# Own rows, turned weights and x2 asked for one slot ahead, and normed rows stored last, on SyncE's list

## The chip, the cores and the metric

The kernel runs on one core of a Trainium2 chip. The metric is the device time of one launch in microseconds (us). TensorE (PE), VectorE (DVE), ScalarE (ACT), GpSimd (POOL) and SyncE (SP) each work through their own list of instructions in order; they meet only at semaphores. SP computes nothing here: its list is DMA transfers and the waits in front of them.

## The reference

The input x is 8 graphs of 2048 rows with 256 channels, and adj holds 8 adjacency matrices of 2048 x 2048. First a graph layer: each row is normalised, takes the channelwise maximum over its first 25 neighbours' normalised rows, and goes through one matmul. Then a token mixer: each row gets 8 x 64 softmax weights, the rows of a graph are summed under these weights into 64 tokens per head, the tokens go through a small bidirectional state-space model, and come back to the rows through the same weights.

```python
def gnn(A, X, W, b):                       # X is layernorm(x)
    scores = where(A != 0, -arange(N), -inf)
    vals, idx = top_k(scores, 25)          # the first 25 neighbours
    feats = where(vals > -inf, X[idx], -inf)
    agg = feats.max(axis=2)
    agg = where(degree <= 25, maximum(agg, 0), agg)
    return relu(concat([X, agg]) @ W + b)

def ffn(x, ...):                           # x is layernorm(x2)
    fx = (x @ W_fx.T + b_fx)               # 8 heads of 64
    xm = (x @ W_x.T + b_x)
    sw = softmax((xm @ W_slice.T + b_slice) / temp)      # 8 x 64 weights a row
    st = einsum('bhnc,bhng->bhgc', fx, sw) / (sw.sum(2) + 1e-5)
    ot = _hydra(st, ...)                   # the state-space model over 64 tokens
    out = einsum('bhgc,bhng->bhnc', ot, sw)
    return out @ out_w.T + out_b

x2 = x + gnn(adj, layernorm(x), ...)
return x2 + ffn(layernorm(x2), ...)
```

## The kernel before

A tile is 128 rows; there are 16 tiles to a graph (called a batch) and 128 in all. The program treats one tile in one **slot**, n = 0 to 127, and two slots are one call of `pair`. Every engine has its own `pair` and its own order of work in it; the loops `over_batches` and `over_batches_by_table` call them in the same order on all engines.

What happens to tile n, with the line of the profile in brackets:

- POOL gathers 24 neighbours' rows for each row of the tile, 24 indirect DMAs (L585), from a table of normalised rows in DRAM. There are two buffers, so the gathers of tile n may start when DVE has reduced tile n-2.
- DVE reduces the gathered rows to their maximum (L770) and joins to it the 25th neighbour, which PE picked by matmuls with 0/1 matrices in the slot before (L1196); the result is agg_f (L774).
- PE turns the tile's own normalised rows (L1232), which SP loaded from the table (L456). Then it finishes an older tile, m = n - 26: it multiplies that tile's turned weights sw_cur by the batch's mix matrix (L1161), and DVE adds x2_back and puts the sum in out_t (L741). Only then, in PE's list, comes the turning of agg_f (L1244), and after it the graph layer's matmul (L1249), the sums of the tile before, the logits (L1268), the picks for tile n+1 (L1196) and the packing of mask bits for tile n+5 (L1171).
- ACT copies the turned rows (L1041), takes the exponentials of tile n-1 (L1007), normalises x2 (L964 to L971), keeps the turned weights of tile n-1 and stores them (L1018, L1022), makes the mask of tile n+5 from the adjacency rows (L998, L1001), and normalises one tile of the next batch's x (`normalise1`, L977 to L990).
- DVE after agg_f: the sum for the finished tile, the head maxima, the keys and the first half of the top-32 search for tile n+4, softmax weights, x2 (L800), the selector for the next picks, the second half of the search, the indices, and then the next reduce.

SP's list in a slot, before: own rows of tile n (L456); turned weights and x2 of tile n-26 (L440, L443); x of tile n+1 (L465); x for `normalise1` (L476); then it waits for `normalise1` and stores the normed rows (L482); then the stores of x2 (L485) and of the finished tile (L447), and the adjacency rows of tile n+6 (L491).

The work is not the same in all slots. Batch 0 finishes no tiles (finishing starts at tile 26), the last batch normalises none, and the first ten slots of batches 1 to 7 are **mixing** slots, in which the state-space model's steps lie between the others on PE, DVE and ACT. In slots 12 and 13 of a batch (`prepare == 2`) two tiles are normalised instead of one, so that slots 14 and 15 normalise none. From slot 122 on (`CATCH_UP`) three tiles are finished in each slot, and a tail after slot 127 runs the last mixing and the last 16 tiles.

Of the kernel before, what the change touches and what calls it, by code (L numbers as in the profile page):

```python
# [26 lines left out]
P = 128  # L27
# [9 lines left out]
PAIRS = TILES // 2  # L37
# [9 lines left out]
LAG = TILES + 2 * MIX_PAIRS  # L47
CHUNK = 4
CATCH_UP = TOTAL - 6
# [3 lines left out]
def adj_ffn(nc, x, adj, gnn_w, gnn_b, wfx_t, b_fx, w_x, b_x, wslice_t, b_slice, temperature,  # L53
# [5 lines left out]
    tables = [nc.dram_tensor(f"normed_table{j}", (ROWS, C), F32, kind="Internal").ap() for j in range(2)]  # L59
# [3 lines left out]
    with ExitStack() as ctx:  # L63
# [71 lines left out]
        xn_t = sb("xn_t", [P, 2, C])  # L135
# [19 lines left out]
        ln_out = sb("ln_out", [P, 2, C])  # L155
# [52 lines left out]
        xn_landed = [sem(f"xn_landed{s}") for s in range(2)]  # L208
        lnx_landed = [sem(f"lnx_landed{s}") for s in range(2)]
        table_stored = [sem(f"table_stored{s}") for s in range(2)]  # L210
# [26 lines left out]
        normed_ready = sem("normed_ready")  # L237
# [3 lines left out]
        xn_free = sem("xn_free")  # L241
# [58 lines left out]
        def exists(m):  # L300

            return not isinstance(m, int) or 0 <= m < TOTAL

        def pairs(eng, b, start, pair, *flags):

            if start < PAIRS - 3:
                with eng.Fori(start, PAIRS - 2) as i:
                    pair(b, i, 1, *flags)  # L310
            else:
                pair(b, start, 1, *flags)
            pair(b, PAIRS - 2, 2, *flags)
            pair(b, PAIRS - 1, 0, *flags)
# [15 lines left out]
            for i in range(PAIRS):  # L330
                pair(B - 1, i, 0, True, i < MIX_PAIRS)

        def over_batches_by_table(eng, pair):


            pair(0, 0, 1, False, 0)
            pairs(eng, 0, 1, pair, False, 0)
            with eng.Fori(0, MIX_PAIRS) as i:
                pair(1, i, 1, False, 1)
            pairs(eng, 1, MIX_PAIRS, pair, True, 1)  # L340
            with eng.Fori(0, (B - 4) // 2) as j:
                for own in range(2):
                    pairs(eng, 2 * j + 2 + own, 0, pair, True, own)
            pairs(eng, B - 2, 0, pair, True, 0)
            with eng.Fori(0, PAIRS - 3) as i:
                pair(B - 1, i, 0, True, 1)
            for i in range(PAIRS - 3, PAIRS):
                pair(B - 1, i, 0, True, 1)
# [12 lines left out]
        def to_normalise(p, s, prepare):  # L361

            if prepare == 2:
                return [(slot, p + PAIRS + s) for slot in range(2)]
            return [(s, p + PAIRS)] if prepare else []
# [3 lines left out]
        def _(sp):  # L369
# [56 lines left out]
            for m in range(3, 6):  # L426
                load_adjacency(m)
            sp.wait_ge(first_table_stored, 16 * TILES // CHUNK)

            def load_picks(table):  # L430
                sp.dma_start(pick_table[:, :, :], table[0:N, :].rearrange("(p m) c -> p m c", m=TILES)
# [4 lines left out]
            def load_to_finish(m, s, loads):  # L436

                sp.wait_ge(final_psum, m + 1)
                sp.wait_ge(swt_stored[s], 16 * loads + 16)
                sp.dma_start(sw_cur[:, s, :], turned[bass.ds(m * P, P), :]).then_inc(swcur_landed[s], 16)  # L440
                sp.wait_ge(out_ready, m + 1)
                sp.wait_ge(x2_stored[s], 16 * loads + 16)
                sp.dma_start(x2_back[:, s, :], x2_rows[bass.ds(m * P, P), :]).then_inc(x2_landed[s], 16)  # L443

            def store_finished(m, s):
                sp.wait_ge(out_ready, m + 3)
                sp.dma_start(out_rows[bass.ds(m * P, P), :], out_t[:, s, :]).then_inc(out_stored[s], 16)  # L447

            def pair(b, i, prepare, finish, own):
                p = b * PAIRS + i  # L450
                for s in range(2):
                    n = 2 * p + s

                    sp.wait_ge(xn_free, n + 1)
                    sp.wait_ge(table_stored[s], 16 * (p + 2))
                    sp.dma_start(xn_t[:, s, :], tables[own][bass.ds((2 * i + s) * P, P), :]).then_inc(xn_landed[s], 16)  # L456
                    ending = to_finish(n, p, s) if finish else []
                    for j, (m, slot, q) in enumerate(ending):
                        if j >= 2:
                            store_finished(m - 2, slot)  # L460
                        load_to_finish(m, slot, q + 1)
                    if exists(n + 1):

                        sp.wait_ge(x_free, n + 1)
                        sp.dma_start(x_t[:, 1 - s, :], x_rows[bass.ds((n + 1) * P, P), :]  # L465
                                     ).then_inc(x_landed[1 - s], 16)
                    if isinstance(i, int) and i == PAIRS - 1 and s == 1 and exists(n + 1):

                        for slot in range(2):
                            sp.wait_ge(table_stored[slot], 16 * (PAIRS * (b + 2) + 1))  # L470
                        sp.wait_ge(picks_psum, n + 1)
                        load_picks(tables[1 - own])
                    for slot, q in to_normalise(p, s, prepare):

                        sp.wait_ge(normed_ready, 2 * q + slot - 1)
                        sp.dma_start(ln_x[:, slot, :], x_rows[bass.ds((2 * q + slot) * P, P), :]  # L476
                                     ).then_inc(lnx_landed[slot], 16)
                    for slot, q in to_normalise(p, s, prepare):

                        row = (2 * i + s if prepare == 1 else 2 * (i + s) + slot) * P  # L480
                        sp.wait_ge(normed_ready, 2 * q + slot + 1)
                        sp.dma_start(tables[1 - own][bass.ds(row, P), :], ln_out[:, slot, :]  # L482
                                     ).then_inc(table_stored[slot], 16)
                    sp.wait_ge(x2_ready, n + 1)
                    sp.dma_start(x2_rows[bass.ds(n * P, P), :], x2[:, s, :]).then_inc(x2_stored[s], 16)  # L485
                    for m, slot, q in ending[-2:]:
                        store_finished(m, slot)
                    if exists(n + 6):

                        sp.wait_ge(adj_used, n + 6)  # L490
                        sp.dma_start(adj_t[:, :], adj_rows[bass.ds((n + 6) * P, P), :]).then_inc(adj_landed, 16)  # L491

            over_batches_by_table(sp, pair)
            sp.wait_ge(gather_free, TOTAL + 2)
            for s in range(2):
                sp.wait_ge(swt_stored[s], 16 * (TOTAL // 2 + 1))
# [464 lines left out]
        def _(act):  # L961
# [49 lines left out]
            def keep_turned(m, s, q):  # L1011

                act.wait_ge(swt_stored[s], 16 * (q + 1))
                act.wait_ge(norm_used, m + 1)
                act.wait_ge(swt_psum, m + 1)
                for k in range(4):
                    cols = slice(k * P, (k + 1) * P)
                    last = nc.scalar.activation(swt_out[:, s, cols], bank[3][:, cols], ACT.Copy,  # L1018
                                                accum_out=norm_part[:, s, k:k + 1])
                last.then_inc(swt_kept, 1)  # L1020
                act.wait_ge(swt_kept, m + 3)
                act.dma_start(turned[bass.ds(m * P, P), :], swt_out[:, s, :]).then_inc(swt_stored[s], 16)  # L1022
# [13 lines left out]
            def pair(b, i, prepare, finish, mixing):  # L1036
                p = b * PAIRS + i
                for s in range(2):
                    n = 2 * p + s
                    act.wait_ge(h_psum, n + 1)  # L1040
                    nc.scalar.activation(h_t[:, :, :], bank[3][:, :].rearrange("p (m c) -> p m c", m=4), ACT.Copy  # L1041
                                         ).then_inc(h_ready, 1)
                    if mixing:
                        mix_steps(b, i, s, 0)
                    if exists(n - 1):
                        exponentials(n - 1)
                    if mixing:
                        mix_steps(b, i, s, 1)
                    act.wait_ge(ln2_var_ready, n + 1)
                    normalise(xn2[:, s, :], x2[:, s, :], mv2, rstd2, xn2_ready)  # L1050
                    act.wait_ge(xn2t_psum, n + 1)
                    nc.scalar.activation(xn2_t[:, :, :], bank[4][:, C:2 * C].rearrange("p (m c) -> p m c", m=2),  # L1052
                                         ACT.Copy).then_inc(xn2t_ready, 1)
                    if exists(n - 1):
                        keep_turned(n - 1, 1 - s, p - 1 + s)
                    if exists(n + 5):
                        make_mask(n + 5)
                    for slot, q in to_normalise(p, s, prepare):
                        normalise1(2 * q + slot, slot, q)
                    if mixing:  # L1060
                        mix_steps(b, i, s, 2)

# [383 lines left out]
```

## Time and profile before

| what | us |
|---|---|
| median of 3 runs | 4601.22 |
| the three runs | 4585.13, 4601.22, 4615.76 |
| profiled execution, whole | 4622.79 |
| its span, first to last instruction | 4621.0 |
| granted TensorE clock over it | 0.822 of full speed |

The profiled execution is one more run of the same program with the profiler on. A slot takes some 30 us in the first and in the last batch and some 37 us between. Busy time counts instructions that compute or transfer on an engine; the time that POOL takes between two gathers is listed as idle with the releaser "issue", which means that the profile shows nothing it waited for.

### The profile page before, as it was taken

How to read it: one execution, taken by the hardware profiler on the slowest of the kernel's cores; microseconds unless marked ns; L12 is line 12 of the kernel's file. 1: busy time of each engine (PE TensorE's matmuls, PEld its weight loads, DVE VectorE, ACT ScalarE, POOL GpSimd, SP SyncE). 2: the span in 40 equal slices, each digit the busy share in tenths (PEclk: the TensorE clock that was granted, in tenths of full speed). 3: DMA queues.
4: the chain of work that ended last, by engine and by line, in shares of the span. 5: the costliest groups of instructions: out<-in, count | busy, mean ns of one | idle time of the engine just before them, and what ended most of it. 6: DMA issues, size and time to landing. Idle time of an engine off the chain costs nothing.

```text
span 4621.0 us, 48900 instructions
## 1 busy us (share of the span) xinstructions
PE 3272.3 (71%) x11984; PEld 2139.4 (46%) x11984; DVE 3238.2 (70%) x5658; ACT 1853.8 (40%) x5388; POOL 2942.3 (64%) x3125
## 2 busy tenths in 40 slices
PE   3676677667776677766776666766767667688877
PEld 2444444444444444443444444444444444455555
DVE  6877767667766676766766676766777667788762
ACT  3444444344433444334433343433444334443320
POOL 6777776676655666556665566656667556677740
PEclk7888777788878888888877887878888788898996
DMA  7555554455544555445554455544555445555542
GB/s 237 177 167 172 190 160 145 149 166 195 163 136 147 165 195 156 131 138 178 175 160 137 145 161 189 168 136 146 162 192 172 138 145 160 190 187 167 188 138 79
DMA packets 338202, 751.13 MB, mean 163 GB/s; under 512 B 71372, under 2 KB 187600, under 8 KB 320529
## 3 DMA queue, kind: packets, MB, share of 16 engines
q0 software_dynamic: 147456, 402.85, 29.3%
q1 hardware_dynamic: 171408, 307.80, 19.2%
q10 hardware_dynamic: 19072, 37.50, 2.3%
q8 instruction: 100, 1.64, 0.1%
q14 instruction: 166, 1.35, 0.1%
HBM read 663.98 MB, written 83.89 MB: 162 GB/s over the span
## 4 chain that ended last, share of the span: by engine, by line
PE 29%; ACT 21%; DMA 15%; DVE 11%; issue 6%; ACTq 6%; DVEq 6%; SPq 5%; POOL 0%; POOLq 0%
ACT sb_mask L998 9%; DMA sb_sw_cur<-turned_weights 8%; PE bank L1161 7%; DMA sb_xn_t<-normed_table 6%; ACTq L978 5%; PE bank L1181 4%; DVEq L772 3%; PE bank L1249 3%; ACT sb_swt_out L1018 3%; DVE sb_top_keys L609 1%; DVE sb_keys L614 1%; ACT sb_ln_out L990 1%; PE bank L1178 1%; ACT sb_ln_out L981 1%; PE bank L1329 1%
## 5 line engine op out<-in xcount | busy, mean ns | idle before, releaser
L585 POOL DMA_INDIRECT sb_gathered<-normed_table,sb_indices x3072 | 2930.4, 954 | 1520.9 <-issue 975.1
L770 DVE TENSOR_REDUCE sb_agg_f<-sb_gathered 128x256 f32<-128x6144 f32 x128 | 1372.1, 10719 | 0.2
L1196 PE MATMUL bank<-sb_pick_table,sb_pick_sel 128*128 128x256 f32 x4096 | 923.7, 384 | 3.4 <-DMA sb_pick_table<-normed_table 3.4
L1196 PEld LDWEIGHTS bank<-sb_pick_table,sb_pick_sel 128*128 128x128 f32 x4096 | 771.5, 191 | 201.6 <-issue 97.1
L1041 ACT ACTIVATE sb_h_t<-bank 128x512 f32<-128x512 f32 x128 | 76.5, 597 | 1628.5 <-PE bank L1244 1620.6
L1232 PE MATMUL bank<-sb_ident,sb_xn_t 128*128 128x128 f32 x256 | 78.1, 404 | 815.2 <-DMA sb_xn_t<-normed_table 806.7
L741 DVE TENSOR_TENSOR sb_out_t<-sb_x_back,bank 128x256 f32<-128x256 f32 x112 | 47.1, 420 | 761.5 <-PE bank L1161 761.5
L998 ACT ACTIVATE sb_mask<-sb_adj_t 128x2048 bf16<-128x2048 int32 x128 | 505.8, 3952 | 111.8 <-ACT sb_swt_out L1018 79.0
L1232 PEld LDWEIGHTS bank<-sb_ident,sb_xn_t 128*128 128x128 f32 x256 | 34.8, 189 | 850.4 <-issue 514.0
L1249 PE MATMUL bank<-sb_gnn_w,sb_h_t 128*128 128x256 f32 x1024 | 337.5, 486 | 87.9 <-ACT sb_h_t L1041 87.9
L1161 PE MATMUL bank<-sb_mix,sb_sw_cur 128*128 128x256 f32 x896 | 354.0, 564 | 48.6 <-DMA sb_sw_cur<-turned_weights 37.9
L1007 ACT ACTIVATE sb_expo<-bank,sb_head_neg 128x64 f32<-128x64 f32 x1024 | 305.1, 327 | 91.5 <-DVE sb_head_neg L745 90.1
L1181 PE MATMUL bank<-sb_sw,sb_xn 128*128 128x512 f32 x512 | 323.4, 767 | 0.0
L1249 PEld LDWEIGHTS bank<-sb_gnn_w,sb_h_t 128*128 128x128 f32 x1024 | 234.9, 241 | 166.3 <-ACT sb_h_t L1041 128.3
L1161 PEld LDWEIGHTS bank<-sb_mix,sb_sw_cur 128*128 128x128 f32 x896 | 244.9, 287 | 133.2 <-issue 61.9
L1268 PE MATMUL bank<-sb_wlog,sb_xn_t 128*128 128x512 f32 x512 | 256.2, 623 | 60.6 <-ACT sb_xn_t L1052 60.6
L649 DVE TENSOR_TENSOR sb_pick_sel<-bank,sb_pick_id 128x2048 f32<-128x2048 f32 x128 | 293.3, 2292 | 3.0 <-PE bank L1188 2.7
L1001 ACT ACTIVATE sb_mask<-sb_mask 128x2048 bf16<-128x2048 bf16 x128 | 244.6, 1911 | 10.3
L609 DVE MAX8 sb_top_keys<-sb_keys 128x8 f32<-128x256 f32 x512 | 219.0, 428 | 40.6 <-issue 0.9
L1007 ACT ACTIVATION_READ_ACCUMULATOR sb_expo<-bank,sb_head_neg 128x1 f32 x1024 | 225.3, 220 | 0.0
L964 ACT ACTIVATE sb_rstd<-sb_mv,sb_eps_col 128x1 f32<-128x1 f32 x128 | 37.7, 294 | 404.8 <-DVE sb_mv L805 398.1
L1171 PE MATMUL bank<-sb_mask,sb_pack 128*128 128x256 bf16 x1024 | 136.1, 277 | 58.8 <-ACT sb_mask L1001 58.8
(207 smaller groups left out, 4230.5 us busy)
## 6 DMA issues: line engine op xcount, KB each, us to landing
sb_adj_t<-in_adj SPq DMA_DIRECT2D x128, 1024.0 KB, 5.9
sb_gathered<-normed_table,sb_indices POOLq DMA_INDIRECT x3072
turned_weights<-sb_swt_out ACTq DMA_DIRECT2D x128, 256.0 KB, 2.4
sb_sw_cur<-turned_weights SPq DMA_DIRECT2D x112, 256.0 KB, 5.6
sb_x_t<-in_x SPq DMA_DIRECT2D x128, 128.0 KB, 5.6
sb_pick_table<-normed_table SPq DMA_DIRECT2D x8, 2048.0 KB, 9.4
sb_xn_t<-normed_table SPq DMA_DIRECT2D x128, 128.0 KB, 5.6
x_rows<-sb_x SPq DMA_DIRECT2D x128, 128.0 KB, 1.9
```

What stands on the lines that cost most here:

```text
L585: pool.indirect_dma_start(out=gathered[:, s, k * C:(k + 1) * C], out_offset=None, in_=tables[own], in_offset=bass.IndirectOffsetOnAxis(ap= ...
L609: v.max(best[:, 8 * r:8 * r + 8], values[:, 0:reach[r]])
L649: v.tensor_tensor(pick_sel[:, :, :], bank[7][:, 0:P].unsqueeze(1).to_broadcast([P, TILES, P]), pick_id[:, :].unsqueeze(2).to_broadcast([P, ...
L770: v.tensor_reduce(agg_f[:, :], gathered[:, s, :].rearrange("p (k c) -> p c k", k=GATHERS), AX_X, ALU.max).then_inc(gather_free, 1)
L998: nc.scalar.activation(mask[:, :, :], adj_t[:, :].rearrange("p (g e) -> p e g", e=SEG), ACT.Sign).then_inc(adj_used, 1)
L1001: nc.scalar.activation(mask[:, :, :], mask[:, :, :], ACT.Square).then_inc(masked, 1)
L1007: last = nc.scalar.activation(expo[:, cols], bank[5][:, cols], ACT.Exp, bias=head_neg[:, h:h + 1], accum_out=head_sum[:, h:h + 1])
L1161: last = mm(bank[7][:, 0:C], sw_cur[:, s, k * P:(k + 1) * P], mix[:, k, :], start=(k == 0), stop=(k == 3))
L1181: mm(bank[k][:, :], xn2[:, s, k * P:(k + 1) * P], sw[:, :], start=False, stop=False, skip_group_check=True)
L1196: last = mm(bank[4][:, C:2 * C], pick_sel[:, j, :], pick_table[:, j, :], start=(j == 0), stop=(j == TILES - 1))
L1249: mm(bank[4][:, 0:C], h_t[:, k, :], wg[:, k, :], start=(k == 0), stop=False)
L1268: mm(bank[5][:, :], xn2_t[:, k, :], wlog[:, k, :], start=(k == 0), stop=False)
```

## The change

SP's list is rewritten, and ACT's changes in slots 12 and 13 of each batch but the last; the lists of PE, DVE and POOL are the same, instruction by instruction and wait by wait.

- The own rows of tile n+1 are loaded in slot n, into the other of the two buffers. Tile 0's are loaded before the loops.
- The turned weights and the x2 of the tile that slot n+1 finishes are loaded in slot n (up to slot 121; from slot 122 on the second and third tile of a slot are loaded in the slot, as before). Tile 0's are loaded by the callback `first_finish`.
- The store of the normed rows moves from before the stores of x2 to the end of the slot (`store_normed`): after the adjacency load where one tile is normalised, before it where two are.
- Where two tiles are normalised, ACT does both before `make_mask` instead of after it.

```diff
+            sp.dma_start(xn_t[:, 0, :], tables[0][0:P, :]).then_inc(xn_landed[0], 16)
...
+            def store_normed(i, s, p, prepare, own):
+
+                for slot, q in to_normalise(p, s, prepare):
+                    row = (2 * i + s if prepare == 1 else 2 * (i + s) + slot) * P
+                    sp.wait_ge(normed_ready, 2 * q + slot + 1)
+                    sp.dma_start(tables[1 - own][bass.ds(row, P), :], ln_out[:, slot, :]
+                                 ).then_inc(table_stored[slot], 16)
...
-                    sp.wait_ge(xn_free, n + 1)
-                    sp.wait_ge(table_stored[s], 16 * (p + 2))
-                    sp.dma_start(xn_t[:, s, :], tables[own][bass.ds((2 * i + s) * P, P), :]).then_inc(xn_landed[s], 16)
+                    if exists(n + 1):
+                        ends = isinstance(i, int) and i == PAIRS - 1 and s == 1
+                        table, row = (tables[1 - own], 0) if ends else (tables[own], (2 * i + s + 1) * P)
+                        sp.wait_ge(xn_free, n + 2)
+                        sp.wait_ge(table_stored[1 - s], 16 * (p + s + 2))
+                        sp.dma_start(xn_t[:, 1 - s, :], table[bass.ds(row, P), :]).then_inc(xn_landed[1 - s], 16)
                     ending = to_finish(n, p, s) if finish else []
-                    for j, (m, slot, q) in enumerate(ending):
-                        if j >= 2:
-                            store_finished(m - 2, slot)
-                        load_to_finish(m, slot, q + 1)
+                    if isinstance(n, int) and n >= CATCH_UP:
+                        for j, (m, slot, q) in enumerate(ending):
+                            if j >= 2:
+                                store_finished(m - 2, slot)
+                            if n > CATCH_UP or j > 0:
+                                load_to_finish(m, slot, q + 1)
+                    elif finish:
+                        load_to_finish(n + 1 - LAG, 1 - s, p + s - LAG // 2 + 1)
...
-                    for slot, q in to_normalise(p, s, prepare):
-
-                        row = (2 * i + s if prepare == 1 else 2 * (i + s) + slot) * P
-                        sp.wait_ge(normed_ready, 2 * q + slot + 1)
-                        sp.dma_start(tables[1 - own][bass.ds(row, P), :], ln_out[:, slot, :]
-                                     ).then_inc(table_stored[slot], 16)
                     sp.wait_ge(x2_ready, n + 1)
                     sp.dma_start(x2_rows[bass.ds(n * P, P), :], x2[:, s, :]).then_inc(x2_stored[s], 16)
                     for m, slot, q in ending[-2:]:
                         store_finished(m, slot)
+                    if prepare == 2:
+                        store_normed(i, s, p, prepare, own)
                     if exists(n + 6):
 
                         sp.wait_ge(adj_used, n + 6)
                         sp.dma_start(adj_t[:, :], adj_rows[bass.ds((n + 6) * P, P), :]).then_inc(adj_landed, 16)
-
-            over_batches_by_table(sp, pair)
+                    if prepare == 1:
+                        store_normed(i, s, p, prepare, own)
+
+            over_batches_by_table(sp, pair, lambda: load_to_finish(0, 0, 1))
...
+                    if prepare == 2:
+                        for slot, q in to_normalise(p, s, prepare):
+                            normalise1(2 * q + slot, slot, q)
                     if exists(n + 5):
                         make_mask(n + 5)
-                    for slot, q in to_normalise(p, s, prepare):
-                        normalise1(2 * q + slot, slot, q)
+                    if prepare == 1:
+                        for slot, q in to_normalise(p, s, prepare):
+                            normalise1(2 * q + slot, slot, q)
```

SP's list in a slot that finishes a tile and normalises one (the tail of one slot and the head of the next), before. Names: xn_t are the own rows, sw_cur the turned weights, x_back the x2 that comes back, ln_x and ln_out the rows that `normalise1` reads and writes, x_rows the x2 in DRAM.

```order
L476 DMA sb_ln_x<-in_x 128x256 [waits normed_ready]
L482 DMA normed_table<-sb_ln_out 128x256 [waits normed_ready]
L485 DMA x_rows<-sb_x 128x256 [waits x2_ready]
L447 DMA out_x<-sb_out_t 128x256 [waits out_ready]
L491 DMA sb_adj_t<-in_adj 128x2048 [waits adj_used]
L456 DMA sb_xn_t<-normed_table 128x256 [waits table_stored1,xn_free]
L440 DMA sb_sw_cur<-turned_weights 128x512 [waits swt_stored1,final_psum]
L443 DMA sb_x_back<-x_rows 128x256 [waits x2_stored1,out_ready]
```

The same place in the changed kernel:

```order
L494 DMA sb_ln_x<-in_x 128x256 [waits normed_ready]
L497 DMA x_rows<-sb_x 128x256 [waits x2_ready]
L458 DMA out_x<-sb_out_t 128x256 [waits out_ready]
L505 DMA sb_adj_t<-in_adj 128x2048 [waits adj_used]
L453 DMA normed_table<-sb_ln_out 128x256 [waits normed_ready]
L470 DMA sb_xn_t<-normed_table 128x256 [waits table_stored0,xn_free]
L443 DMA sb_sw_cur<-turned_weights 128x512 [waits swt_stored0,final_psum]
L446 DMA sb_x_back<-x_rows 128x256 [waits x2_stored0,out_ready]
```

The store of the normed rows went from ahead of the three other stores and loads to behind them, and the three loads behind it are now those of the slot after (table_stored0 for table_stored1 shows the other buffer).

ACT's list in slot 12 of batch 0, where two tiles are normalised, from the store of the turned weights on, before:

```order
L1022 DMA turned_weights<-sb_swt_out 128x512 [waits swt_kept]
L998 ACTIVATE sb_mask<-sb_adj_t 128x2048 [waits bits_psum,adj_landed]
L1001 ACTIVATE sb_mask<-sb_mask 128x2048
L977 ACTIVATE sb_ln_out,sb_moments<-sb_ln_x 128x256 [waits lnx_landed0,table_stored0]
L979 ACTIVATE sb_moments<-sb_moments 128x1
```

The same slot in the changed kernel, from the second of the two normalisations to the first instruction of the next slot:

```order
L993 ACTIVATE sb_ln_out,sb_moments<-sb_ln_x 128x256 [waits lnx_landed1,table_stored1]
L995 ACTIVATE sb_moments<-sb_moments 128x1
L997 ACTIVATE sb_ln_out,sb_moments<-sb_ln_x,sb_moments 128x256
L1000 ACTIVATE sb_rstd<-sb_moments,sb_eps_col 128x1
L1002 ACTIVATE sb_rstd<-sb_rstd 128x1
L1004 ACTIVATE sb_rstd<-sb_moments,sb_rstd 128x1
L1006 ACTIVATE sb_ln_out<-sb_ln_x,sb_rstd 128x256
L1014 ACTIVATE sb_mask<-sb_adj_t 128x2048 [waits bits_psum,adj_landed]
L1017 ACTIVATE sb_mask<-sb_mask 128x2048
L1057 ACTIVATE sb_h_t<-bank 128x512 [waits h_psum]
```

The mask was made ahead of both normalisations; now its two instructions stand behind the last instruction of the second one. In the other slots nothing moves on ACT.

## Rows read from the trace of the kernel before

**Rows 1.** The page's first section: engine, busy us (share of span), instructions.

```profile
PE 3272.3 (71%) x11984; PEld 2139.4 (46%) x11984; DVE 3238.2 (70%) x5658; ACT 1853.8 (40%) x5388; POOL 2942.3 (64%) x3125
```

**Rows 2.** Waits, whole span: instruction <- releaser: us in total, times, longest.

```profile
POOL sb_gathered L585 <- issue: 975.1, 2986, 19.1
PE bank L1232 <- DMA sb_xn_t<-normed_table: 806.7, 116, 11.5
DVE sb_out_t L741 <- PE bank L1161: 761.5, 98, 15.5
POOL sb_gathered L585 <- DVE sb_agg_f L770: 505.8, 74, 21.6
```

**Rows 3.** Waits of SP's own queue, whole span, same columns.

```profile
SPq L482 <- ACT sb_ln_out L990: 3063.7, 112, 40.4
```

**Rows 4.** Timeline at slots 67 and 68: start, us, engine, line, x count [idle <- releaser].

```profile
2424.29 0.40 ACT L977 ACTIVATE sb_ln_out<-sb_ln_x 128x256 f32<-128x256 f32 x1
...
2426.80 0.60 ACT L990 ACTIVATE sb_ln_out<-sb_ln_x,sb_rstd 128x256 f32<-128x256 f32 x1
...
2427.42 0.36 SPq L482 DMA_DIRECT2D normed_table<-sb_ln_out  x1
...
2429.01 0.35 SPq L491 DMA_DIRECT2D sb_adj_t<-in_adj  x1
2430.12 0.36 SPq L456 DMA_DIRECT2D sb_xn_t<-normed_table  x1
...
2431.59 0.48 DVE L774 SCALAR_TENSOR_TENSOR sb_agg_f<-sb_agg_f,sb_floor,bank 128x256 f32<-128x256 f32 x1 [0.18 <-issue]
...
2434.60 0.69 PE L1232 MATMUL bank<-sb_ident,sb_xn_t 128*128 128x128 f32 x2 [6.81 <-DMA sb_xn_t<-normed_table]
2435.28 3.78 PE L1161 MATMUL bank<-sb_mix,sb_sw_cur 128*128 128x256 f32 x8
2438.86 0.49 PE L1244 MATMUL bank<-sb_ident,sb_agg_f 128*128 128x128 f32 x2
2439.10 0.42 DVE L741 TENSOR_TENSOR sb_out_t<-sb_x_back,bank 128x256 f32<-128x256 f32 x1 [7.04 <-PE bank L1161]
```

**Rows 5.** Lines L585 and L770: count, ns min/median/max, first to last start.

```profile
L585 POOL DMA_INDIRECT sb_gathered<-normed_table,sb_indices x3072: 940/946/1467, 32.0 to 4463.3; - x192
...
L770 DVE TENSOR_REDUCE sb_agg_f<-sb_gathered x128: 10503/10717/10890, 84.6 to 4474.0; 128x256 f32<-128x6144 f32 x128
```

**Rows 6.** Four stretches: us, busy by engine PE to POOL, PEclk, DMA share, GB/s.

```profile
96.10:578.30 482.20, 337.86 (x1183) 220.57 (x1182) 381.05 (x671) 234.78 (x680) 365.48 (x384) 0.82 0.54 174
2276.10:2663.80 387.70, 277.17 (x1003) 180.96 (x1003) 261.14 (x455) 144.52 (x429) 235.56 (x249) 0.79 0.47 149
2663.80:2867.80 204.00, 136.87 (x494) 89.99 (x493) 141.92 (x249) 92.34 (x264) 130.31 (x138) 0.84 0.55 175
4009.60:4313.00 303.40, 251.75 (x1003) 163.88 (x1003) 259.10 (x454) 123.85 (x348) 228.85 (x240) 0.89 0.57 184
```

**Rows 7.** POOL's waits from 4009.6 to 4313.0 (slots 113 to 122).

```profile
POOL sb_gathered L585 <- DVE sb_agg_f L770: 6.3, 6, 4.7
```

**Rows 8.** A DVE wait from 2276.1 to 2663.8 (ten mixing slots of batch 4).

```profile
DVE sb_out_t L741 <- PE bank L1161: 89.3, 10, 14.8
```

**Rows 9.** The same from 2663.8 to 2867.8 (the other six slots).

```profile
DVE sb_out_t L741 <- PE bank L1161: 49.2, 6, 12.9
```

**Rows 10.** DVE waits from 96.1 to 578.3 (slots 2 to 17).

```profile
DVE sb_head_rec L750 <- ACT sb_expo L1007: 37.1, 13, 5.9
DVE sb_x L800 <- PE bank L1250: 19.3, 15, 1.7
```

**Rows 11.** Timeline at slots 80 and 81, columns as in Rows 4.

```profile
2878.50 0.48 DVE L774 SCALAR_TENSOR_TENSOR sb_agg_f<-sb_agg_f,sb_floor,bank 128x256 f32<-128x256 f32 x1 [0.18 <-issue]
...
2879.03 0.69 PE L1244 MATMUL bank<-sb_ident,sb_agg_f 128*128 128x128 f32 x2 [1.28 <-DVE sb_agg_f L774]
...
2893.37 10.80 DVE L770 TENSOR_REDUCE sb_agg_f<-sb_gathered 128x256 f32<-128x6144 f32 x1
```

More of the change, by code:

```diff
@@ L331, in over_batches, with over_batches_by_table @@
                 pair(B - 1, i, 0, True, i < MIX_PAIRS)
-        def over_batches_by_table(eng, pair):
+        def over_batches_by_table(eng, pair, first_finish=None):
             pair(0, 0, 1, False, 0)
@@ L339, in over_batches_by_table @@
                 pair(1, i, 1, False, 1)
+            if first_finish:
+                first_finish()
             pairs(eng, 1, MIX_PAIRS, pair, True, 1)
```

## The prediction

> **What bounds the kernel now.** Begin with the busy shares [rows 1]: PE 71%, DVE 70%, POOL 64%. None is full, so the waits must say who holds whom. Over the whole span [rows 2] PE waits 806.7 us, 116 times, for a slot's own rows, and DVE waits 761.5 us, 98 times, for the finished tile's matmuls that stand right behind the turning of those rows in PE's list. POOL waits 505.8 us for DVE to free a gather buffer. SP's own queue [rows 3] waits 3063.7 us in 112 slots for ACT's normalised rows, and the next slot's own rows are queued behind that wait.
>
> The timeline of one slot shows the loop [rows 4]. ACT ends its normalisation at 2427.40. SP stores the rows at 2427.42, issues three more transfers and asks for the own rows at 2430.12. PE turns them at 2434.60, finishes the old tile from 2435.28 for 3.78 us and turns agg_f at 2438.86. But agg_f had been ready since 2431.59 + 0.48 = 2432.07. So the slot lost 6.8 us, and DVE, which comes to the finished tile's sum right after agg_f, sat idle for 7.04 us.
>
> What would be next without that? POOL. Its 3,072 gathers take 0.954 us each, but 975.1 us of idle time lie between them with nothing waited for [rows 2], 0.3 us a gather: 2942.3 + 975.1 = 3917 us, 85% of the span. Two stretches run at this pace now [rows 6]. From 96.1 to 578.3 there are 384 gathers in 482.2 us, 1.2557 us each, 30.14 us a slot. From 4009.6 there are 240 in 303.4 us, 1.2642 each, or 1.2575 without the 1.6 us of DVE waits that fall inside (6.3 less the 4.7 just ahead of its first gather) [rows 7]. The first is batch 0, which finishes no tile; the second is the last batch, which normalises none, so that SP isn't held back there. Batch 4 in between takes 387.7 us for its ten mixing slots and 204.0 for the other six: 591.7 against 16 x 30.14 = 482.
>
> **The change, part by part.** *Own rows, turned weights and x2 a slot ahead.* Transfer counts stay the same. SP still comes to the head of its list after ACT's normalised rows, at about 2427.8 in the slot shown, but what it asks for then is used a slot later. The old price from request to use was 2434.60 - 2430.12 = 4.5 us [rows 4]; it now has some 30 us of cover. Should that cover go, the cost is the 806.7 us that stands in rows 2, no more.
>
> *What the slot becomes.* PE turns the own rows and finishes the old tile during DVE's reduce, 0.69 + 3.78 us inside 10.7 [rows 4, 5], and waits for agg_f instead of being waited for. Slot 80 ran like that by chance [rows 11]: agg_f at 2878.50, PE on it 0.53 us later, the next reduce at 2893.37. Reduce and all, from agg_f to the next agg_f that is about 14.9 + 10.8 = 25.7 us, under POOL's 30.14.
>
> For the mixing slots I take DVE's wait out of the stretch: (387.7 - 89.3) / 10 = 29.8 us a slot [rows 6, 8]; for the others (204.0 - 49.2) / 6 = 25.8 [rows 6, 9]. Both lie under POOL's pace, so POOL binds everywhere, and its two buffers let single long mixing slots through: after the gathers of one tile are in, the next but one can start as soon as a reduce of 10.7 us is done, which leaves some 17 us of the 30.14 as slack.
>
> *Normed rows stored last.* The store still goes at ACT's end, 2427.4; the x2, output and adjacency transfers go up to 5 us earlier. Its readers are POOL and SP in the next batch, two slots or more away: nothing on the path.
>
> *Two normalisations ahead of the mask.* In slots 12 and 13 of batches 0 to 6 the mask comes two normalisations later, 2 x (2427.40 - 2424.29) = 6.2 us [rows 4], and with it PE's packing, behind which the next own rows and the next finished tile are queued. Price: 0 if POOL's slack hides it, 14 x 6.2 = 87 us if it doesn't. DVE's 25.8 against 30.14 leaves 4.3 us a slot and the buffers 17 more; I take 0.
>
> *More waits on SP.* Each extra wait names work of the slot before and is met when SP arrives; its cost, a few instructions on a queue that waits 3063.7 us, I put at nothing.
>
> **The sum.** Up to the third slot's first gather, at 96.1 [rows 6], nothing changes. The remaining 126 x 24 = 3,024 gathers put the last one's start at 96.1 + 3,023 x 1.2557 = 3892 us. From there to the end it was 4621.0 - 4463.3 = 157.7 us [rows 5]. DVE began the last reduce at 4474.0, 9.8 us after the last gather's end; some of that was lag, so 0 to 9.8 us may go, and I take 5. That is 3892 + 158 - 5 = 4045 us of span, plus the 1.8 us around it (4622.79 - 4621.0): 4047. With 1.2642 a gather it would be 4078 without the 5 us. I add 3 us for a stray wait and predict **4050 us**. The three runs of before lie 0.15 to 0.8% below the profiled one (median 0.5%). Whether that is the profile's load or chance the rows don't tell, so I leave the forecast and let the low end take 0.8% of 4042: about 4010.
>
> **A rule weighed.** POOL is the bound here by busy time plus 0.3 us behind every gather. The Trainium skill (Perfetto Trace Analysis, Identifying the Most-Contended Engine) ranks vector, scalar and GpSimd engines by occupancy and has you optimise the highest first. By that, POOL with 64% stands behind DVE, and the next floor would be DVE's work, not POOL's. It becomes rival three.
>
> **Rivals.**
>
> *One: DVE waits for something else in the mixing slots.* With the finished tile out of the way, DVE could meet the exponentials or the graph matmul too early, as in batch 0, where it waits 37.1 + 19.3 = 56.4 us in 16 slots, 3.5 a slot [rows 10]. Then mixing slots take 33.3 and others 29.3 us, 509 a batch against 482; six batches are 162 us more, 4210 us. Against it: in batch 0 PE was late with agg_f because of the own rows, which is what goes away; slot 80 shows no such loss [rows 11].
>
> *Two, slower than before: PE's clock.* PE would wait for agg_f in every slot. In the mixing slots it is busy 277.17 us in ten slots at a granted 0.79 of full speed [rows 6]. If waiting brought the clock down, 27.7 x 0.79 / c us a slot exceeds the present 37 us (591.7 / 16) below c = 0.59, and the kernel is slower; at 0.5, the lower level (1.2 of 2.4 GHz), 43.8 us a slot or some 128 x 6.8 = 870 us more than 4600, near 5470. Against it: the last batch, where POOL sets the pace, had 0.89, and batch 0 had 0.82.
>
> *Three, faster than forecast: POOL's gaps close.* If the 0.3 us behind a gather were not POOL's own, DVE's 29.8 and 25.8 us, 453 a batch, would bind: 6 x 29 us less, about 3880. Against it: the gaps stand in 2,986 places with no releaser, in slots where POOL has nothing to wait for too. That is the case of the page's ranking, and the trace speaks against it.
>
> *Four: the wait only moves.* SP might reach its requests so late that they still arrive after agg_f. It would have to be over 20 us later than in rows 4. Price: no change, 4600.
>
> **Chances.** Forecast 0.74, rival one 0.16, two 0.03, three 0.03, four 0.04. I count over 1% as a change, about what a measurement of this kernel can tell: faster 0.93, same 0.04, slower 0.03. The forecast's own range is 4010 to 4090 (4078 and a few long slots). Rival one reaches from there to 4210, and the unhidden mask would add 87 to 4050, 4137. I set 4010 to 4200, which leaves out rivals two, three and four and the worst of one.
>
> **What would show it.** Right: PE's wait for own rows falls from 806.7 us to a few tens, and DVE's on the finished tile with it; POOL's waits for DVE fall from 505.8 us to under 50; every batch takes 482 to 490 us; DVE now waits for gathers. Wrong: POOL still waits hundreds of us for DVE (rival one, with the exponentials or the graph matmul as releaser), a granted clock under 0.7 (two), gathers closer than 1.25 us (three), or own rows still among PE's top waits (four). The mask's step shows as long slots 12 and 13.

## The result and the profile after

The changed kernel takes **4054.41 us** (median of four runs, 4052.58 to 4059.34) against 4594.82 us (four runs of before, taken with them, 4585.13 to 4615.76): a ratio of 0.882, 95% interval 0.8786 to 0.8854. The forecast was 4050 in a range of 4010 to 4200. The profiled execution took 4053.48 us, with a span of 4051.7.

The page's first section answers to [rows 1]. The same work fills more of a shorter span; POOL's 73% are now busy time at its own full pace.

```profile
PE 3170.1 (78%) x11984; PEld 2095.3 (52%) x11984; DVE 3228.0 (80%) x5658; ACT 1847.4 (46%) x5388; POOL 2944.5 (73%) x3125
```

The waits over the whole span, as in [rows 2], lines renumbered (L1264 turns agg_f, L757 sums the finished tile, L656 makes the indices as soon as the gathers have landed):

```profile
POOL sb_gathered L601 <- issue: 950.7, 3059, 19.1
PE bank L1264 <- DVE sb_agg_f L790: 382.9, 86, 11.5
DVE sb_indices L656 <- DMA sb_gathered<-normed_table,sb_indices: 318.5, 74, 8.7
DVE sb_out_t L757 <- PE bank L1181: 64.2, 28, 4.6
POOL sb_gathered L601 <- DVE sb_agg_f L786: 6.0, 13, 2.3
```

PE's 806.7 us for own rows are gone; it waits for agg_f instead. DVE's wait on the finished tile fell from 761.5 to 64.2 us, and DVE now waits for gathers. POOL, which waited 505.8 us for DVE, waits 6.0. The chain of work that ended last, followed back from the end, says the same by engine. First before, where POOL's share rounds to nothing, then after:

```profile
PE 29%; ACT 21%; DMA 15%; DVE 11%; issue 6%; ACTq 6%; DVEq 6%; SPq 5%; POOL 0%; POOLq 0%
```

```profile
POOL 46%; issue 17%; PE 12%; DVE 12%; DVEq 9%; DMA 2%; ACT 1%; SPq 1%; POOLq 0%; ACTq 0%
```

SP's queue, as in [rows 3]. Its wait for the normed rows is 515.9 us where it was 3063.7, because SP has already waited for x2 and for the mask on the way there; behind all three it now has a slot in hand.

```profile
SPq L497 <- DVE sb_x L816: 1456.6, 128, 22.8
SPq L505 <- ACT sb_mask L1014: 1153.5, 122, 18.3
SPq L453 <- ACT sb_ln_out L1006: 515.9, 112, 9.2
```

The slot of [rows 4] in the changed kernel (timeline, same columns):

```profile
2118.81 0.35 SPq L505 DMA_DIRECT2D sb_adj_t<-in_adj  x1
...
2123.04 0.60 ACT L1006 ACTIVATE sb_ln_out<-sb_ln_x,sb_rstd 128x256 f32<-128x256 f32 x1
...
2123.66 0.33 SPq L453 DMA_DIRECT2D normed_table<-sb_ln_out  x1
...
2123.91 0.38 PE L1252 MATMUL bank<-sb_ident,sb_xn_t 128*128 128x128 f32 x2
2124.13 1.89 PE L1181 MATMUL bank<-sb_mix,sb_sw_cur 128*128 128x256 f32 x8
2124.98 0.36 SPq L470 DMA_DIRECT2D sb_xn_t<-normed_table  x1
...
2131.46 0.48 DVE L790 SCALAR_TENSOR_TENSOR sb_agg_f<-sb_agg_f,sb_floor,bank 128x256 f32<-128x256 f32 x1 [0.18 <-issue]
2131.85 0.41 DVE L757 TENSOR_TENSOR sb_out_t<-sb_x_back,bank 128x256 f32<-128x256 f32 x1
2131.99 0.69 PE L1264 MATMUL bank<-sb_ident,sb_agg_f 128*128 128x128 f32 x2 [5.97 <-DVE sb_agg_f L790]
```

PE turns the own rows a microsecond before SP asks for the next ones, has the old tile done 6 us before agg_f, and turns agg_f 0.05 us after it is ready (2131.46 + 0.48 = 2131.94). The old tile's matmuls take 1.89 us here and took 3.78 in [rows 4]. The granted clock makes that difference. It was 0.50 over the matmuls of [rows 4], the lower level (1.2 GHz), after PE had been idle for 6.81 us; here, with PE busy for the 6.5 us up to them, it is 1.00 (2.4 GHz). The two stretches, before and after, in the columns of [rows 6]:

```profile
2434.60:2439.10 4.50, 4.50 (x12) 3.27 (x12) 0.00 (x0) 0.00 (x0) 3.45 (x4) 0.50 0.64 210
```

```profile
2124.13:2126.02 1.89, 1.89 (x10) 1.33 (x8) 1.89 (x1) 1.66 (x6) 1.58 (x2) 1.00 0.66 182
```

PE's idle time now lies behind these matmuls, ahead of agg_f. Over the span the old tiles' matmuls take 231.0 us instead of 354.0, and the graph layer's, which follow agg_f, 391.4 instead of 337.5.

Four stretches against [rows 6], same columns:

```profile
94.50:577.40 482.90, 344.09 (x1188) 223.44 (x1188) 378.65 (x671) 235.64 (x681) 365.92 (x385) 0.81 0.54 174
2001.80:2306.40 304.60, 252.35 (x1002) 166.52 (x1001) 260.70 (x456) 144.21 (x428) 231.02 (x242) 0.88 0.59 188
2306.40:2486.60 180.20, 140.26 (x494) 93.35 (x493) 140.98 (x248) 91.51 (x264) 136.63 (x144) 0.82 0.62 201
3449.30:3752.20 302.90, 247.74 (x990) 164.57 (x989) 255.39 (x441) 116.85 (x342) 229.74 (x240) 0.86 0.55 179
```

And the gather line's instructions over the span, in the columns of [rows 5]:

```profile
L601 POOL DMA_INDIRECT sb_gathered<-normed_table,sb_indices x3072: 942/946/1454, 32.0 to 3901.2; - x192
```

Batch 4, the second and third row, takes 304.6 + 180.2 = 484.8 us where it took 591.7. From the first gather of a batch to the first of the next, batches 0 to 6 take 483.0 to 485.1 us each. The outer two stretches are unchanged to 0.7 us (482.9 against 482.2, 302.9 against 303.4). The granted clock in batch 4's mixing slots went from 0.79 to 0.88.

### The profile page after: what moved, and what is told of

The parts are those of the page before. It is cut to its first block, busy times and chain, and to the rows that moved or that the text cites. A ratio compares the mean times of both kernels' runs of the same rounds, so it can differ in the third digit from the quotient of the medians.

```text
span 4051.7 us, 48982 instructions
## 1 busy us (share of the span) xinstructions
PE 3170.1 (78%) x11984; PEld 2095.3 (52%) x11984; DVE 3228.0 (80%) x5658; ACT 1847.4 (46%) x5388; POOL 2944.5 (73%) x3125
## 4 chain that ended last, share of the span: by engine, by line
POOL 46%; issue 17%; PE 12%; DVE 12%; DVEq 9%; DMA 2%; ACT 1%; SPq 1%; POOLq 0%; ACTq 0%
POOL sb_gathered L601 46%; DVEq L788 7%; DVE sb_agg_f L786 2%; PE bank L1216 2%; DVE sb_pick_sel L665 2%; PE bank L1349 1%; DMA sb_gathered<-normed_table,sb_indices 1%; DVE sb_top_keys L625 1%; PE bank L1201 1%; DVE sb_keys L630 1%; PE bank L1181 1%; DVE sb_shared L889 1%; PE bank L1430 1%; PE bank L1288 1%; PE bank L1269 1%
## 5 line engine op out<-in xcount | busy, mean ns | idle before, releaser
L601 POOL DMA_INDIRECT sb_gathered<-normed_table,sb_indices x3072 | 2932.6, 955 | 956.6 <-issue 950.7
L1269 PE MATMUL bank<-sb_gnn_w,sb_h_t 128*128 128x256 f32 x1024 | 391.4, 549 | 87.8 <-ACT sb_h_t L1057 87.8
L1264 PE MATMUL bank<-sb_ident,sb_agg_f 128*128 128x128 f32 x256 | 68.2, 357 | 383.0 <-DVE sb_agg_f L790 382.9
L1269 PEld LDWEIGHTS bank<-sb_gnn_w,sb_h_t 128*128 128x128 f32 x1024 | 268.4, 275 | 176.7 <-ACT sb_h_t L1057 126.9
L656 DVE TENSOR_SCALAR sb_indices<-sb_first 128x24 uint32<-128x24 f32 x128 | 27.6, 215 | 324.6 <-DMA sb_gathered<-normed_table,sb_indices 318.5
L1264 PEld LDWEIGHTS bank<-sb_ident,sb_agg_f 128*128 128x128 f32 x256 | 32.3, 169 | 425.4 <-DVE sb_agg_f L790 418.5
L1181 PE MATMUL bank<-sb_mix,sb_sw_cur 128*128 128x256 f32 x896 | 231.0, 404 | 21.8 <-DMA sb_sw_cur<-turned_weights 10.6
L1191 PE MATMUL bank<-sb_mask,sb_pack 128*128 128x256 bf16 x1024 | 145.5, 290 | 105.8 <-ACT sb_mask L1017 99.1
L1181 PEld LDWEIGHTS bank<-sb_mix,sb_sw_cur 128*128 128x128 f32 x896 | 173.2, 204 | 49.0 <-issue 27.9
```

Of the source, the lines that this page charges most:

```text
L601: pool.indirect_dma_start(out=gathered[:, s, k * C:(k + 1) * C], out_offset=None, in_=tables[own], in_offset=bass.IndirectOffsetOnAxis(ap= ...
L1181: last = mm(bank[7][:, 0:C], sw_cur[:, s, k * P:(k + 1) * P], mix[:, k, :], start=(k == 0), stop=(k == 3))
L1269: mm(bank[4][:, 0:C], h_t[:, k, :], wg[:, k, :], start=(k == 0), stop=False)
```

## The experiments

All times are medians; ratios are to the kernel before, run beside it on the same chip. The kernel before took 4594.82 us beside the changed kernel, 4600.44 beside the first four experiments, 4609.85 beside the runs with 23 gathers and with a longer normalisation, and 4609.79 beside the last two kinds (adjacency, 20 gathers); so some 10 to 15 us between kernels of different groups say nothing. "Late store" below is the changed place of the normed rows' store.

**Own rows alone a slot ahead** (the finished tile's two transfers are asked for in their own slot again).

```diff
-                    if isinstance(n, int) and n >= CATCH_UP:
...
-                    elif finish:
-                        load_to_finish(n + 1 - LAG, 1 - s, p + s - LAG // 2 + 1)
+                    for j, (m, slot, q) in enumerate(ending):
+                        if j >= 2:
+                            store_finished(m - 2, slot)
+                        load_to_finish(m, slot, q + 1)
...
```

> The changed kernel, but the turned weights and x2 of the finished tile are again asked for in the slot that uses them; own rows stay a slot ahead, normed rows stay stored last. Theory (a slot needs both transfers early, because the finished tile stands between the own rows and agg_f on TensorE): the weights are asked for at about 2428.7 in the slot of rows 4 instead of 2430.85 and need some 5 us, so TensorE ends the finished tile only 1 to 2 us earlier than before; 94 slots, 90 to 190 us: 4400 to 4510 us, and TensorE's top transfer wait is the one for sw_cur. Rival (only the own rows matter, the weights arrive in time anyway): 4050 to 4080 us.

Measured: 4279.97 us, ratio 0.9285 (0.9233 to 0.9338), faster than both numbers expected of the theory, and far from the rival's. TensorE now waits 349.0 us for sw_cur:

```profile
PE bank L1177 <- DMA sb_sw_cur<-turned_weights: 349.0, 98, 5.6
```

**Weights and x2 alone a slot ahead** (own rows in their own slot).

```diff
...
-                    if exists(n + 1):
...
-                        sp.dma_start(xn_t[:, 1 - s, :], table[bass.ds(row, P), :]).then_inc(xn_landed[1 - s], 16)
+                    sp.wait_ge(xn_free, n + 1)
+                    sp.wait_ge(table_stored[s], 16 * (p + 2))
+                    sp.dma_start(xn_t[:, s, :], tables[own][bass.ds((2 * i + s) * P, P), :]).then_inc(xn_landed[s], 16)
```

> The changed kernel, but the own rows are again asked for in the slot that uses them; weights and x2 stay a slot ahead, normed rows stay stored last. Theory: the own rows are asked for right behind the normed rows' store, 2.3 us earlier than before (three transfers no longer between), and still arrive after agg_f: 2.3 us in 94 slots, 4340 to 4440 us, with TensorE's wait for own rows still over 400 us. Rival (only the weights matter): 4050 to 4080 us.

Measured: 4168.11 us, ratio 0.9035 (0.8972 to 0.9097), again better than expected, and not the rival's. The wait for own rows is 333.9 us, not "over 400":

```profile
PE bank L1248 <- DMA sb_xn_t<-normed_table: 333.9, 115, 5.6
```

**Everything a slot ahead, but the store in its old place** (and ACT's old order in slots 12 and 13).

```diff
+                    store_normed(i, s, p, prepare, own)
                     sp.wait_ge(x2_ready, n + 1)
...
-                    if prepare == 2:
-                        store_normed(i, s, p, prepare, own)
...
-                    if prepare == 1:
-                        store_normed(i, s, p, prepare, own)
...
```

> The changed kernel with all transfers a slot ahead, but the normed rows stored in their old place in SyncE's list (ahead of the stores of x2 and of the finished tile and of the adjacency load) and ScalarE's old order in slots 12 and 13. Theory (with a slot of cover it doesn't matter where SyncE waits for ScalarE): 4045 to 4070 us, GpSimd never held up. Rival (the gain is from no longer queueing everything behind the normed rows): over 4200 us.

Measured: 4057.59 us (4049.34 to 4062.65), ratio 0.8801 (0.875 to 0.8852): the changed kernel's time. With the requests a slot ahead neither the store's place nor ACT's order in slots 12 and 13 is worth anything that can be measured. There the adjacency load again goes out 0.7 us ahead of the own rows, and the turned weights land in 6.7 us (median) where they take 3.9 in the changed kernel; with a slot of cover that costs nothing.

**The late store alone**, nothing a slot ahead (both edits of the first two experiments together; ACT's new order in slots 12 and 13 stays in).

> The kernel before with only the store of the normed rows moved to the end of the slot and ScalarE's new order in slots 12 and 13; nothing is asked for a slot ahead. Theory: own rows and weights are asked for 2.3 us earlier in some 94 slots, so 150 to 220 us less: 4370 to 4450 us. Rival (the gain is from the store's place): 4050 to 4150 us.

Measured: 4283.96 us, ratio 0.9296 (0.9241 to 0.9351): 316 us less, half as much again as the most expected, though not the rival's 4050. This explains the two misses above: they stand on the same late store. From here own rows alone add nothing (4279.97), weights alone 116 us, both together 230. The turned weights are waited for just behind the own rows, 0.8 us longer each time (67.3 us, 86 times), so with the own rows early the wait for the weights takes their place:

```profile
PE bank L1173 <- DMA sb_sw_cur<-turned_weights: 67.3, 86, 2.2
```

The part I had missed shows in the list of transfers (KB each, median us from issue to landing). First before, then with the late store:

```profile
sb_xn_t<-normed_table SPq DMA_DIRECT2D x128, 128.0 KB, 5.6
```

```profile
sb_xn_t<-normed_table SPq DMA_DIRECT2D x128, 128.0 KB, 3.7
```

The own rows land 1.9 us sooner. Before, SP issued the 1 MB adjacency load 0.7 us ahead of them (median; 1.1 us in [rows 4]); with the late store it goes out 5.5 us ahead of them. The request itself moved less than the 2.3 us that I expected: it is issued 2.36 us behind the store's issue before (median over 105 slots of the trace) and 0.99 us behind it with the late store, 1.4 us sooner. The two together, 3.3 us in the 94 slots of the expectation, are 310 us, an estimate from these medians, against the 316 measured.

**The adjacency load between store and own rows.** That reading was put to the test on the late store alone:

```diff
-                    if prepare == 2:
-                        store_normed(i, s, p, prepare, own)
+                    store_normed(i, s, p, prepare, own)
                     if exists(n + 6):
 
                         sp.wait_ge(adj_used, n + 6)
                         sp.dma_start(adj_t[:, :], adj_rows[bass.ds((n + 6) * P, P), :]).then_inc(adj_landed, 16)
-                    if prepare == 1:
-                        store_normed(i, s, p, prepare, own)
```

> The kernel with the normed rows stored late and nothing a slot ahead, but the 1 MB adjacency load again behind that store and so right ahead of the own rows in SyncE's queue. Theory (the 316 us that the late store alone gave are two things: own rows asked for 2.3 us earlier, and landing in 3.7 instead of 5.6 us because no adjacency transfer runs just ahead of them): the landing goes back to some 5.6 us and the request comes about 1 us later than with the adjacency first, 2 to 3 us in 94 slots, 4470 to 4570 us. Rival (the transfers don't disturb each other, only the request's time counts): 0.6 to 1.1 us a slot, 4340 to 4390 us.

Measured: 4488.75 us, ratio 0.9724 (0.9684 to 0.9764), as the theory had it. The landing is 5.4 us again:

```profile
sb_xn_t<-normed_table SPq DMA_DIRECT2D x128, 128.0 KB, 5.4
```

So about 200 of the 316 us (4488.75 - 4283.96 = 205) hang on where the adjacency load stands, through the landing and the request together: the request is now issued 1.61 us behind the store's issue, where it was 0.99. The same estimate, 0.6 us at the request and 1.7 at the landing in 94 slots, gives 216. Whether the small load is held up by the queue that it shares with the large one or by the DMA engines behind all queues, no run tells; none moved either load to another queue. What ACT's new order, which is in both kernels, is worth without the early requests was not run by itself.

**23 gathers a tile, in the changed kernel and in the kernel before.** The 24th neighbour is left out.

```diff
-                    for k in range(GATHERS):
+                    for k in range(23):
...
-                    v.wait_ge(rows_gathered[s], 16 * GATHERS * (p + 1))
+                    v.wait_ge(rows_gathered[s], 16 * 23 * (p + 1))
-                    v.tensor_reduce(agg_f[:, :], gathered[:, s, :].rearrange("p (k c) -> p c k", k=GATHERS), ...
+                    v.tensor_reduce(agg_f[:, :], gathered[:, s, 0:23 * C].rearrange("p (k c) -> p c k", k=23), ...
```

> The changed kernel with 23 gathers a tile instead of 24 (the 24th neighbour is left out of the maximum; VectorE's reduce reads 23 rows). Theory (GpSimd's gathers are the bound from end to end): 126 x 1.2557 = 158 us less, 3890 to 3905 us. Rival (the chain over TensorE and VectorE is the bound and GpSimd merely keeps pace): the reduce alone is shorter, 10.7 / 24 = 0.45 us a slot, 57 us: about 4000 us.

Measured: 3906.07 us (3901.07 to 3907.96), 148 us less than the changed kernel: a microsecond above the theory's range, and far from the rival's 4000. DVE's reduce, at 10.32 us instead of 10.69 (medians), would give 128 x 0.38 = 48 us.

> The kernel before with 23 gathers a tile (the 24th neighbour left out). Theory (GpSimd sets the pace in the first and the last batch only, SyncE's late requests in between): 32 slots x 1.26 = 40 us less, 4540 to 4580 us. Rival (GpSimd was the bound there too): 158 us less, about 4440 us.

Measured: 4595.29 us, ratio 0.9971 (0.9949 to 0.9993): 13 us less by the ratio, under the 30 to 70 us that the range stands for. So the theory's size was wrong: batch 0, where 20 us should have gone, took 474.3 us from its first gather to the next batch's, 11.7 less than before. What holds it up there is not shown. One gather fewer is worth 148 us in one kernel and 13 in the other: POOL sets the time of the changed kernel and didn't set that of the kernel before. The last gather of the changed kernel's version starts at 3737.7 us, 163.5 earlier; the rest was lost behind it.

```profile
L601 POOL DMA_INDIRECT sb_gathered<-normed_table,sb_indices x2944: 942/946/1439, 32.0 to 3737.7; - x197
...
L786 DVE TENSOR_REDUCE sb_agg_f<-sb_gathered x128: 9980/10316/10482, 84.0 to 3753.1; 128x256 f32<-128x5888 f32 x128
```

The last reduce starts 15 us after the last gather does; in the changed kernel that is 4 us.

**A longer normalisation on ACT, in both kernels.**

```diff
+                for _ in range(extra):
+                    nc.scalar.activation(ln_out[:, s, :], ln_x[:, s, :], ACT.Copy)
+                    act.drain()
                 nc.scalar.activation(ln_out[:, s, :], ln_x[:, s, :], ACT.Identity, scale=rstd1[:, 1:2],
...
-                        normalise1(2 * q + slot, slot, q)
+                        normalise1(2 * q + slot, slot, q, 10 if prepare == 1 else 0)
```

The copies run where one tile is normalised in the slot, 84 slots in all.

> The kernel before with the same ten copies. Theory (own rows are asked for behind ScalarE's normalisation, so each slot grows by the full 4.7 us, less what batch 0 has in hand): 300 to 400 us more, 4900 to 5000 us. Rival (the loop doesn't run over the normalisation): 4600 us.

Measured: 5100.35 us, ratio 1.1046 (1.1003 to 1.1088), some 490 us more and above the 5000 of the theory. The 840 copies took 350.1 us and 60.2 of idle time before them, 410 in all. DVE's waits show where the loss came out, and that not all of it went through the own rows:

```profile
DVE sb_out_t L741 <- PE bank L1164: 1121.8, 95, 20.9
DVE sb_head_rec L750 <- ACT sb_expo L1010: 281.3, 48, 21.6
```

The wait for the finished tile grew by 360 us (761.5 in [rows 2]), as the theory had it, and the wait for ACT's exponentials by 121 (160.0 before): 481 us, where the profiled span grew by 480. The loop did run over the normalisation. Why the exponentials came later too is not shown.

> The changed kernel with ten more 128x256 copies in ScalarE's normalisation of one tile where one is normalised in the slot (84 slots), some 4.7 us a slot ahead of the normed rows. Theory (with requests a slot ahead ScalarE's normalisation has slack): 4050 to 4075 us. Rival (ScalarE's end still sets the slot): 84 x 4.7 = 395 us more, about 4450 us.

Measured: 4103.49 us (4102.51 to 4113.68), 49 us more: a tenth of the other kernel's loss, but outside what I expected. POOL was held up:

```profile
POOL sb_gathered L601 <- DVE sb_agg_f L786: 52.9, 23, 9.8
```

DVE waits longer in that kernel for the finished tile (148.7 us against 64.2) and for ACT's exponentials (98.7 against 28.8). That fits a DVE that falls further behind in some slots than the two gather buffers hide; which slots those are was not followed up.

**20 gathers a tile**, the same edit with 20, to find the next bound.

> The changed kernel with 20 gathers a tile (four neighbours left out of the maximum), to see what binds next. Theory (VectorE's own work, 29.8 us in mixing slots and 25.8 in others less 1.8 us of a shorter reduce): 425 us a batch against GpSimd's 16 x 25.1 = 402, 3560 to 3650 us, with GpSimd waiting for VectorE. Rival (GpSimd still binds): 94 + 126 x 25.1 + 157, about 3420 us. Rival (a chain over TensorE and ScalarE binds, as in rival one of the prediction): over 3700 us.

Measured: 3681.22 us (3679.09 to 3691.82), between the theory and its last rival. POOL waits for DVE, as it should, but a batch takes longer than DVE's work as I had counted it. The starts of the reduces of slots 48 and 64, a batch apart:

```profile
1345.51 8.85 DVE L786 TENSOR_REDUCE sb_agg_f<-sb_gathered 128x256 f32<-128x5120 f32 x1
...
1785.90 8.85 DVE L786 TENSOR_REDUCE sb_agg_f<-sb_gathered 128x256 f32<-128x5120 f32 x1
```

That is 440 us, not 425. The waits of DVE and POOL in that kernel:

```profile
POOL sb_gathered L601 <- DVE sb_agg_f L786: 245.3, 74, 13.2
DVE sb_out_t L757 <- PE bank L1181: 151.6, 67, 6.3
DVE sb_agg_f L790 <- PE bank L1216: 79.5, 18, 6.3
DVE sb_head_rec L766 <- ACT sb_expo L1023: 51.9, 27, 2.9
```

Run flat out, DVE waits for PE's finished tile and picks and for ACT's exponentials: a chain like that of rival one, milder, and with the finished tile still as its largest wait. With 24 gathers the reduce is some 1.6 us longer (10.69 against 9.06, medians), so that chain would want about 440 + 16 x 1.6 = 466 us a batch, an estimate from these two kernels that lets the longer reduce count in full. POOL's 484 lie only 18 us above it.

## Why the prediction was right, step by step

*The loop over SP's request.* Right. Both transfers had to come early, since either alone leaves 114 us or more on the table (4168.11 and 4279.97 against 4054.41). And the loop did run over ACT's normalisation: lengthening it cost the kernel before ten times as much as the changed one.

*The cover.* Right. The prediction gave the requests some 30 us of cover; in the trace 30.5 us pass from the request for the own rows to their turning (median of 128, the least 20.8). Nothing is left to wait for: PE's wait for own rows is out of the list, and 10.6 us are left for sw_cur, in 5 places.

*POOL as the next bound.* Right, by the 23-gather pair. The pace was 1.2592 us a gather, (3901.2 - 94.5) / 3,023, against 1.2557 in the sum, so the last gather started at 3901 instead of 3892. The tail behind it took 150.5 us, 4051.7 - 3901.2, where 153 were set. The third slot's first gather came at 94.5 instead of 96.1. That the span came to 4052 against the 4045 of the sum, 4048 with the stray wait, is these three small terms: +11 for the pace, -2 for the earlier start, -2.5 for the tail.

*Mixing slots at 29.8 and others at 25.8 us.* This term was too small, and the forecast held all the same, because it only had to stay under POOL's pace, which it did with less room than I thought. The 20-gather kernel shows 440 us a batch where those two numbers give 425. The margin that I wrote as 482 against 453 is about 484 against 466. The 17 us of slack that a buffer was to leave is 30.14 - 10.7 = 19.4 by the rows; it enters no sum and only backs the 0 for the mask.

*Store last, and the two normalisations ahead of the mask.* At nothing, as predicted, once the requests are a slot ahead. PE's wait for the mask did grow, from 58.8 us (4 times) to 99.1 (16 times), and cost nothing: with the store and ACT's order as they were, the time is the same (4057.59). But taken alone the late store is worth 316 us. What I expected of it by itself was the request alone, 2.3 us, from [rows 4]; it was 1.4 us at the request and 1.9 at the landing, because of the adjacency load that goes out just ahead of the own rows. It didn't enter the sum, since the forecast was made from POOL's pace and not by adding up gains.

*Rivals.* One did not come about, and is nearer than I gave it room. Two: the clock rose, to 0.845 over the span from 0.822. Three: the 0.3 us gaps behind the gathers stand, 950.7 us in 3,059 places. So an engine at 73% by busy time sets the pace beside one at 80%. By occupancy, the ranking that the Trainium skill gives (Perfetto Trace Analysis, Identifying the Most-Contended Engine), DVE would be worked on first. The runs speak against that order: one gather in 24 less takes 148 us off, where the shorter reduce alone would give 48. Four did not come about.

*The low end.* I let it reach down for the 0.15 to 0.8% by which the runs of before lay under their profiled one. It looks like chance: later runs of the kernel before spread from 4581.63 to 4632.94, while the changed one keeps within 4052.58 to 4059.34 and its profiled execution is like the others.

## What to carry to other kernels

Where two transfers feed work that stands ahead of the critical work in an engine's list, both have to be early; tested apart, one looked worth nothing here and the other half of what both gave. When a stall goes, make the forecast from the pace of the next engine in a stretch where it already runs free, with its issue gaps counted, rather than from the sum of the stalls. The place of a large load in a queue can matter as much as the time at which a small one is asked for.

## What the runs showed of the hardware

A 128 KB load landed in 5.6 us (median) with a 1 MB load issued 0.7 us (median) ahead of it in the same queue, and in 3.7 us with that load 5.5 us ahead; with the large load put back it was 5.4 us. The gap of 0.3 us behind an indirect DMA stood in nearly all of 3,072, whether POOL was the bound or not, so 24 gathers take 30.1 to 30.2 us of which 22.9 count as busy. The same eight matmuls took 3.78 us at a granted clock of 0.50, after 6.81 us without work on PE, and 1.89 us at 1.00, behind other matmuls.
